# Row one-hots by half-precision scalar comparisons, one weighted copy in five on VectorE, chosen experts in natural order, and an expert stage without a block

**Profile.** The page is one execution under the profiler, slowest core; times in us unless marked ns, Lnnn a source line. Parts: engine busy times, 40 slices in busy tenths (PEclk is TensorE's granted clock), DMA queues, the critical chain, the costliest instruction groups (busy, mean ns, idle before and its releaser), DMA issues. The chain is left out here.

```text
span 1056.8 us, 21350 instructions
## 1 busy us (share of the span) xinstructions
PE 842.4 (80%) x5571; PEld 568.2 (54%) x5571; DVE 693.8 (66%) x1825; ACT 396.2 (37%) x988; POOL 534.5 (51%) x560
## 2 busy tenths in 40 slices
PE   5999986766676666667666676926999999999995
PEld 2444444443444343444434344915777777777773
DVE  4886836776666666667666666785666666666663
ACT  4444431112112221122210000654666666666663
POOL 2200007777777777777777776002444444444442
PEclk9999998986766767776777767556999999999998
DMA  7754454455545555454544333830322332323331
GB/s 230 269 194 180 181 192 135 145 145 143 156 145 145 154 150 147 144 154 145 154 134 131 105 105 101 271 97 27 54 47 48 53 48 48 53 44 51 53 47 22
DMA packets 71835, 128.15 MB, mean 121 GB/s; under 512 B 14262, under 2 KB 46798, under 8 KB 71598
## 3 DMA queue, kind: packets, MB, share of 16 engines
q0 software_dynamic: 29520, 66.19, 26.1%
q1 hardware_dynamic: 27534, 42.96, 11.6%
q10 hardware_dynamic: 14672, 17.63, 5.5%
HBM read 86.80 MB, written 39.94 MB: 120 GB/s over the span
## 5 line engine op out<-in xcount | busy, mean ns | idle before, releaser
L786 POOL DMA_INDIRECT gathered<-y_table,pair_table x391 | 373.8, 956 | 245.3 <-POOLq L231 126.5
L841 PE MATMUL p_sum<-gathered,hot_w 128*128 x830 | 323.6, 541 | 154.6 <-SPq L777 149.1
L841 PEld LDWEIGHTS p_sum<-gathered,hot_w 128*128 128x128 f32 x830 | 198.3, 264 | 276.3 <-issue 247.3
L865 DVE TENSOR_TENSOR acc<-p_sum,acc 128x256 f32 x415 | 176.0, 424 | 168.6 <-PE p_sum L841 162.2
L1347 PE MATMUL p_h<-xe_h,w1h 128*128 128x128 f16 x896 | 176.5, 221 | 2.3 <-DVE xe_l L1405 2.3
L1347 PE MATMUL p_h<-xe_l,w1h 128*128 128x128 f16 x896 | 176.3, 221 | 0.0
L1347 PE MATMUL p_h<-xe_h,w1l 128*128 128x128 f16 x896 | 176.2, 221 | 0.0
L1358 PE MATMUL p_y<-w,h_h 128*128 x448 | 169.9, 380 | 1.6 <-DVE h_l L1427 1.2
L1284 POOL DMA_INDIRECT out<-y,slot_add x56 | 88.6, 1582 | 160.3 <-PE p_x L1334 138.5
L1309 ACT ACTIVATE h<-p_h,params 128x128 f32<-128x128 f32 x448 | 128.3, 368 | 108.3 <-PE p_h L1347 108.3
L851 DVE TENSOR_SCALAR hot_w<-iota_row,pair_table 128x128 f32<-128x128 f32 x415 | 151.6, 366 | 2.8 <-PEq L231 2.8
(11 more groups left out here) (239 smaller groups left out, 937.8 us busy)
## 6 DMA issues: line engine op xcount, KB each, us to landing
y_table<-ystage SPq DMA_DIRECT2D x48, 512.0 KB, 2.6
x_first<-in_L_ffn_W ACTq DMA_DIRECT2D x64, 256.0 KB, 3.0
gathered<-y_table,pair_table POOLq DMA_INDIRECT x391, 2.8
out<-acc SPq DMA_DIRECT2D x5, 640.0 KB
xn_table<-xn SPq DMA_DIRECT2D x5, 640.0 KB, 4.2
wg<-in_L_gnn_W SPq DMA_DIRECT2D x8, 256.0 KB, 6.3
x_in<-in_x SPq DMA_DIRECT2D x3, 640.0 KB, 5.3
w1h<-in_x SPq DMA_DIRECT2D x1, 1280.0 KB
```

What stands on the lines that cost most here:

```text
L786: pool.indirect_dma_start(out=gathered[:, (t + 1) % RING, :], out_offset=None, in_=y_table[:, :], in_offset=bass.IndirectOffsetOnAxis(ap=r ...
L841: pe.matmul(p_sum[p % SUMS][:, 0:D], hot_w[:, p % HOTS, :], gathered[:, ds(need[p % UNROLL] % RING, 1), :].rearrange("p a d -> p (a d)"), ...
L865: V.tensor_tensor(here, p_sum[p % SUMS][:, 0:D], here, ALU.add).then_inc(added, 1)
```

**Timings so far.**

| what | value |
|---|---|
| median of 3 runs | 1057.52 us (1056.64 to 1058.94) |
| the profiled execution, its own time | 1058.57 us |
| its span in the trace | 1056.8 us |
| PE, DVE, ACT, POOL busy | 80%, 66%, 37%, 51% of the span |
| granted TensorE clock from 690 to 730 us, and from 730 us on | 0.50, then 0.99 to 1.00 |
| the ten units: first one-hot starts, list read by DVE | 700.63 us, 715.94 us |
| gate work of VectorE between units 0 and 1 | 701.74 to 703.48 us |
| five matmuls of a unit | 0.65 us |
| two matmuls over the chosen experts (200 columns each) | 695.55 to 696.04 us |
| last instruction of the list, first gather of the expert stage | 716.82 (0.22 long), 717.96 us |
| first matmul of the experts | 724.33 us |

**Reference program.**

```python
x = x + gnn(layernorm(x), ...)            # messages by edge type, mean, projection, relu
xt = layernorm(x)
probs = softmax(xt @ Wr + br)
top_p, top_idx = top_k(probs, 2)
weights = top_p / top_p.sum(axis=-1, keepdims=True)
xn = (xt - mean(xt)) * rsqrt(var(xt) + 1e-5)
xe = xn[None] * ln_g[:, None] + ln_b[:, None]
h = gelu(einsum('end,edh->enh', xe, W1) + b1[:, None])
y = einsum('enh,ehd->end', h, W2) + b2[:, None]
out = x + (weights[:, :, None] * take(y, top_idx)).sum(axis=1)
```

**Change tried.** The row one-hots are made tile by tile with a comparison of a half-precision index row with one scalar per partition, in place of one comparison over five tiles. The first of a unit's five weighted copies is made by VectorE, so that ScalarE makes four. The chosen experts are stored as (tile, expert), and the matmuls over them read them as (expert, tile). The expert stage's functions are called straight, without a block; their bodies are unchanged.

```diff
+            iota_row_h, iota_slot_h = arr("iota_row_h", [P], F16), arr("iota_slot_h", [ST], F16)
...
-            chosen = arr("chosen", [NX, NT], F16)
+            chosen = arr("chosen", [NT, NX], F16)
...
+                    pool.iota(iota_row_h[:], [[1, P]], base=0, channel_multiplier=0, **imp).then_inc(iotas_ready, 1)
+                    pool.iota(iota_slot_h[:], [[1, ST]], base=0, channel_multiplier=0, **imp).then_inc(iotas_ready, 1)
...
-                        for t in range(TG):
+                        for t in range(1, TG):
                             no = u // 2 * TG + t
                             ins = nc.scalar.activation(slot_hot[:, u % 2, t, 1, :], slot_hot[:, u % 2, t, 0, :], ACT.Copy,
                                                        scale=tok_c[:, no:no + 1])
...
-                    flat = chosen[:].rearrange("p e t -> p (e t)")
-                    pe.matmul(p_tot[:, 0:NT * NX], ones_h[:], flat, start=True, stop=True)
-                    pe.matmul(p_later[:, 0:NT * NX], later_h[:], flat, start=True, stop=True).then_inc(ranks_ready, 1)
+                    by_expert = chosen[:].rearrange("p t e -> p e t")
+                    pe.matmul(p_tot[:, 0:NT * NX], ones_h[:], by_expert, start=True, stop=True)
+                    pe.matmul(p_later[:, 0:NT * NX], later_h[:], by_expert, start=True, stop=True).then_inc(ranks_ready, 1)
...
-                        return V.tensor_tensor(chosen[:, :, at].rearrange("p e t -> p t e"), both[:, at, :], per_tile(valid[:, at]),
+                        return V.tensor_tensor(chosen[:, at, :], both[:, at, :], per_tile(valid[:, at]),
                                                ALU.mult)
...
-                    dve.wait_ge(iotas_ready, 10)
+                    dve.wait_ge(iotas_ready, 12)
...
-                        V.tensor_tensor(row_hot[:, k, :, :], iota_row[:].unsqueeze(1).to_broadcast([P, TG, P]),
-                                        slot_row[:, k, tiles].unsqueeze(2).to_broadcast([P, TG, P]), ALU.is_equal
-                                        ).then_inc(row_hots, 1)
+                        first = tiles.start
+                        V.tensor_scalar(slot_hot[:, k, 0, 1, :], iota_slot_h[:], slot_tile[:, k, first:first + 1],
+                                        tok_c[:, first:first + 1], ALU.is_equal, ALU.mult)
+                        for t in range(TG):
+                            ins = V.tensor_scalar(row_hot[:, k, t, :], iota_row_h[:], slot_row[:, k, first + t:first + t + 1],
+                                                  None, ALU.is_equal)
+                        ins.then_inc(row_hots, 1)
...
-            with nc.Block() as block:
-                @block.sync
-                def _(sp):
-                    sp.wait_ge(y_added[0], 16 * (ST // 2))
-                    sp.wait_ge(y_added[1], 16 * (ST // 2))
...
+            def expert_stage_sync(sp):
+                sp.wait_ge(y_added[0], 16 * (ST // 2))
+                sp.wait_ge(y_added[1], 16 * (ST // 2))
...
+            expert_stage_sync(nc.sync)
+            expert_stage_gpsimd(nc.gpsimd)
+            expert_stage_scalar(nc.scalar)
+            expert_stage_tensor(nc.tensor)
+            expert_stage_vector(nc.vector)
```

More of the change, by code:

```diff
@@ L1256, in exists @@
                 return not isinstance(s, int) or 0 <= s < ST
-            with nc.Block() as block:
-                @block.sync
-                def _(sp):
-                    sp.wait_ge(y_added[0], 16 * (ST // 2))
-                    sp.wait_ge(y_added[1], 16 * (ST // 2))
[L1264 to L1282, removed]
-                            pool.sem_inc(issue_clear)
[L1284 to L1343, removed]
-                        for c in range(KC):
[L1345 to L1363, removed]
-                    def tick(s, half, par, before, expert):
-                        pe.wait_ge(xe_ready, s + 1)
-                        for hc in range(HC):
-                            if hc == HALF // 2:
-                                turn(s + 1, half + par, 1 - par)
-                            up(s, par, expert, hc)
-                            if hc == HC - 3:
-                                after = expert_at(pe, packs, s + 1)
-                            if exists(s - 1):
-                                down(s - 1, 1 - par, before, hc)
-                        return after
-                    pe.wait_ge(packs_ready, 1)
-                    packs = packs_of(ENG.PE)
-                    before, expert = None, expert_at(pe, packs, 0)
-                    turn(0, 0, 0)
-                    for s in range(ST):
-                        after = tick(s, s // 2, s % 2, before, expert)
-                        before, expert = expert, after
-                    for hc in range(HC):
-                        if hc == HALF:
-                            pe.wait_ge(h_ready, 2 * ST)
-                        down(ST - 1, (ST - 1) % 2, before, hc)
-                @block.vector
-                def _(dve):
-                    V = nc.vector
-                    def apply_ln(s, par, expert):
-                        if exists(s):
-                            dve.wait_ge(turned, s + 1)
-                            wait_from_first(dve, xe_ready, s)
-                            V.tensor_copy(gate_now[:, s % 4:s % 4 + 1], rows[:, par, ds(expert + D, 1)]).then_inc(gate_kept, 1)
-                            for c in range(KC):
-                                V.tensor_scalar(xe[:, c, :], p_x[:, c * P:(c + 1) * P], params[:, ds(expert * KC + (G0 + c), 1)],
-                                                params[:, ds(expert * KC + (B0 + c), 1)], ALU.mult, ALU.add).then_inc(xe_made, 1)
-                    def x_lo(s, par):
-                        if exists(s):
-                            dve.wait_ge(xe_hi, s + 1)
-                            V.tensor_tensor(xe_l[:, par, :, :], xe[:], xe_h[:, par, :, :], ALU.subtract).then_inc(xe_ready, 1)
-                    def weigh(s, half, par, expert):
-                        if exists(s):
-                            dve.wait_ge(y_made, s + 1)
-                            if s == 0:
-                                dve.wait_ge(b2_loaded, 16)
-                            wait_from_first(dve, y_ready, s)
-                            V.scalar_tensor_tensor(y_lo[:], p_y[par][:, D:2 * D], 1.0 / W_SCALE,
-                                                   b2_rows[:, ds(expert, 1), :].rearrange("p a d -> p (a d)"),
-                                                   ALU.mult, ALU.add).then_inc(y_lo_made, 1)
-                            dve.wait_ge(y_lo_made, s + 1)
-                            V.scalar_tensor_tensor(y0[:], p_y[par][:, 0:D], 1.0 / W_SCALE, y_lo[:],
-                                                   ALU.mult, ALU.add).then_inc(y_part, 1)
-                            dve.wait_ge(y_part, s + 1)
-                            wait_from_first(dve, y_added[par], 16 * half)
-                            V.tensor_scalar(y[:, par, :], y0[:], gate_now[:, s % 4:s % 4 + 1], None, ALU.mult).then_inc(y_ready, 1)
-                    def hidden_lo(s, par, k):
-                        dve.wait_ge(h_hi, 2 * s + (k + 1))
-                        at = slice(k * HALF * P, (k + 1) * HALF * P)
-                        V.tensor_tensor(h_l[:, par, at], h32[:, k, :], h_h[:, par, at], ALU.subtract).then_inc(h_ready, 1)
-                    def tick(s, half, par, before, after):
-                        apply_ln(s + 1, 1 - par, after)
-                        x_lo(s + 1, 1 - par)
-                        hidden_lo(s, par, 0)
-                        weigh(s - 1, half - 1 + par, 1 - par, before)
-                        then = expert_at(dve, packs, s + 2)
-                        hidden_lo(s, par, 1)
-                        return then
-                    link(dve, V.tensor_tensor(ended[:], end_e[:].unsqueeze(1).to_broadcast([P, ST, NX]),
-                                              iota_slot[:].unsqueeze(2).to_broadcast([P, ST, NX]), ALU.is_le))
-                    link(dve, V.tensor_reduce(expert_f[:], ended[:], AX.X, ALU.add))
-                    link(dve, V.tensor_scalar(expert_c[:], expert_f[:], float(NX - 1), None, ALU.min))
-                    digits = expert_c[:].rearrange("p (g k) -> p g k", k=PACK)
-                    link(dve, V.tensor_copy(packed_f[:], digits[:, :, PACK - 1]))
-                    for k in range(PACK - 2, -1, -1):
-                        link(dve, V.scalar_tensor_tensor(packed_f[:], packed_f[:], float(NX), digits[:, :, k], ALU.mult, ALU.add))
-                    V.tensor_copy(packed[:], packed_f[:]).then_inc(packs_ready, 1)
-                    dve.wait_ge(packs_ready, 1)
-                    packs = packs_of(ENG.DVE)
-                    before, expert, after = None, expert_at(dve, packs, 0), expert_at(dve, packs, 1)
-                    apply_ln(0, 0, expert)
-                    x_lo(0, 0)
-                    for s in range(ST):
-                        then = tick(s, s // 2, s % 2, before, after)
```

(172 more changed lines are left out.)

**Effect.** The kernel needs nearly the same time, 0.44% less.

| what | before | after |
|---|---|---|
| median of 5 runs | 1057.94 us (1056.64 to 1059.14) | 1053.31 us (1052.54 to 1054.05) |
| ratio, 95% interval | | 0.9956 (0.9943 to 0.9970) |
| the profiled execution, its own time | 1058.57 us | 1054.05 us |
| its span | 1056.8 us | 1052.8 us |

The kernel became 4.6 us faster, outside the predicted range on the fast side. The clock is no part of it: over 690 to 722 us the granted clock is 0.50 in both traces (the lower of TensorE's two levels, 1.2 GHz), and from 722 to 1045 us it is 0.99 in both.

A forecast was written before the change was run, and what follows sets the result against it. Between edge sums and experts one chain binds all engines; ScalarE bounds the ten units, VectorE after the change. Units +1.0, choice -0.6, jump -0.4, end -1.2 sum to -1.2 us: 1056.3 us, range 1053.6 to 1059.2 us.

The forecast's parts named there:

- The end of the program: Last add's issue to span end, 6.9 us: mostly landing and program's end, 1.2 us saved as the block's part.
- The jump into the expert stage: Between finished list and first gather, 0.9 us: without the block a jump is saved, taken as 0.4 us.
- The ten units: Router stage: ScalarE falls to 1.00 us, VectorE then decides; a unit goes from 1.25 to 1.37 us, about 1 us lost.
- The estimate of 0.16 us: VectorE's row comparisons in the units: half-precision scalar operations of 128 columns start about 0.16 us apart, against 0.20 us.
- The choice: Router's write of chosen experts: natural order cuts 1.05 to 0.37 us; less 0.1 us for strided matmul reads, 0.6 us gained.
- the stride: Two matmuls reading the choice with a stride: 0.1 us taken back from the gain.

**Why the prediction was wrong.**

**The main cause.** The gain is the drain that a block puts on GpSimd when it closes. It is one instruction at the end of GpSimd's function, ahead of the barrier of all engines that closes the block. In the expert stage GpSimd issues the last indirect add, and behind it the drain ran for 6 to 7 us, while the add landed 2.3 us after its issue ended; SyncE, which closes the program, waited 4.6 us in the closing barrier behind that landing. Without the block the span ends with the landing. With the block taken away and nothing else changed, the kernel before went from 1057.84 to 1053.53 us; with the block kept and only GpSimd's drain left out, it went to 1053.16 us; with one barrier with drains added to the changed kernel, it was back at 1058.22 us.

**The end of the program: the step that failed.** The prediction put most of the 6.9 us between the last add's issue and the end down to the landing and the program's end, and sized the block's part at 1.2 us. It measured 4.6 us in the span and 0.5 us behind it, and the landing was only 2.3 us. A term for the block's end was in the sum, but it was mis-sized by almost four times, and it named the barrier: of the 4.6 us, barrier and jumps without GpSimd's drain are 0.4 us and the drain, which the prediction did not name, is 4.15 us (with only the drain left out, 2.75 us pass from the last issue to the end of the span in place of 6.90 us). The trace of before could have said it: the add before the last ended its issue at 1045.38 us and the wait for its landing ended at 1047.58 us, 2.2 us later, so only some 2.2 of the 6.9 us could be landing, and SyncE's waits show 4.6 us behind the landing. A stretch without records at the end of a trace is not to be shared out by feeling; the queue of the engine that closes the program says what it waits for.

**The jump into the expert stage: wrong.** 0.4 us was taken for it. From the finished list to the first gather it took 717.04 to 717.96 us before and 717.97 to 718.89 us after, 0.92 us both times. Nothing was saved: the barrier that closes the router stage is still there (VectorE waits 0.30 us in it both times), and the jump into the expert stage is too cheap to be seen.

**The ten units: right, and the size too.** It was forecast that ScalarE is relieved (five copies to four), that VectorE then decides, that a unit goes from 1.25 to 1.37 us, and that 1.0 us is lost. The unit measured 1.38 us and the ten units with the gate work grew from 15.31 to 16.42 us, 1.1 us. ScalarE's relief shows at the end of them alone: from the last unit's start to the list it took 2.29 us in place of 2.49 us. The estimate of 0.16 us for a half-precision comparison of 128 columns, against 0.20 us with 32-bit input, measured 0.16 us. By the Trainium skill, page "VectorE: DVE Perf Modes", section "The perf-mode tier table (the rule you actually need)", such a scalar operation runs at four elements per cycle with 16-bit data in SBUF and at two with 32-bit data; the trace agrees in direction. It does not help here: five of them together take 0.81 us where one 32-bit comparison of 640 columns took 0.74 us.

**The choice: half right.** It was forecast that the write falls to 0.37 us, that the matmuls reading it with a stride cost 0.1 us more, and that 0.6 us is gained. The write in natural order fell from 1.05 to 0.37 us, as forecast. But the two matmuls that now read it with a step of 16 bytes went from 0.32 and 0.37 us to 0.51 and 0.53 us at the same clock of 0.50, and the scan behind them started 1.42 us after the choice's start in place of 1.73 us. 0.3 us was gained and not 0.6 us: the stride costs 0.38 us from the first matmul's start to its second's end, where 0.1 us had been allowed. The Trainium skill, page "SBUF — State Buffer", section "Door 1: The DMA port swizzle (why `[64,N]` ≈ `[32,N]`)", says that SBUF has lines of 16 bytes and that reads which change the line each time pay a penalty. The longer reads agree with that, though no run here varied the step.

**The sum.** The prediction had +1.0 (units) - 0.6 (choice) - 0.4 (jump) - 1.2 (end) = -1.2 us. Measured in the traces: +1.1 - 0.3 + 0.0 - 4.6 = -3.8 us in these stretches. With 0.5 us outside the span and -0.2 us in the stretches that no edit touched, it is the 4.5 us between the two profiled executions; the medians are 4.6 us apart. The router edits cost 0.8 us together by the trace; with them alone the time was 1058.21 against 1057.84 us, a ratio of 1.0004 (0.9994 to 1.0014), which does not resolve the loss. No run takes the router edits apart: the share of each is read from the trace.

**What to carry to other kernels.**

When a kernel ends with an indirect transfer of GpSimd, look at what stands between its landing and the end of the span: a barrier or a block's end with a drain of GpSimd costs several microseconds there, and here the kernels without it ended on another engine's wait for the transfer's own semaphore. Ask for the drain where it is hidden (GpSimd idle since long, as at the router's end) and leave it out where GpSimd was the last to work. And before one engine's work is given to another in a loop, compare their times per round: here ScalarE was relieved by 0.25 us, but VectorE had 1.1 us of 1.25 us already.

This kernel has a second such place, which no run here tried. The block of the edge sums closes while GpSimd has just issued its last gather. In the trace of before:

```profile
651.15 0.95 POOL L786 DMA_INDIRECT gathered<-y_table,pair_table  x1 [0.30 <-issue]
...
655.11 0.43 DVE L865 TENSOR_TENSOR acc<-p_sum,acc 128x256 f32 x1 [0.29 <-PE p_sum L841]
...
656.92 0.14 POOL L990 IOTA iota_e<- 128x8 f32 x1 [4.83 <-POOLq L771]
...
656.95 1.49 DVE L1095 SCALAR_TENSOR_TENSOR acc<-acc,x_first 128x1280 f32<-128x1280 f32 x1 [1.41 <-PEq L771]
```

VectorE waits 1.41 us there, where the router's closing barrier took 0.30 us. If GpSimd's drain is the late one again, leaving it out is worth about 1.1 us, which is an estimate from these two waits.

**What the runs showed of the hardware.**

- GpSimd's drain behind an indirect transfer took about 6.0 us when it began after the landing, and about 6.7 us when it could begin right after the issue; both are worked out from SyncE's waits and the end of the span, as the drain has no record. At the end of the router stage, with GpSimd idle for over 50 us, the whole barrier let VectorE go on after 0.3 us; that shows the drain hidden, not its length.
- A barrier of five engines without that drain took 0.2 us behind the last arrival.
- In every run the device time exceeds the span by 1.7 to 1.8 us where the program closes with a barrier, and by 1.2 to 1.3 us where it does not.
- The profile names TensorE's queue for a barrier that GpSimd held up.
- Two matmuls of 200 half-precision columns at the clock of 0.50 took 0.32 and 0.37 us with packed columns, and 0.51 and 0.53 us with columns 16 bytes apart.
- Scalar comparisons of 128 half-precision columns with one scalar per partition start 0.16 us apart on VectorE; one 32-bit operation of 128 columns with such a scalar takes 0.20 us of its row.
